# Self-attention loop of a fused Perceiver layer: GpSimd computes 1/std ahead of its residual additions, the w1 load in two parts, other VectorE orders at the stage ends

**Profile.** How to read it: one execution, slowest core, us unless ns; L and a number is a source line. 1 busy time by engine, 2 the same in 40 slices (tenths; PEclk the granted TensorE clock), 3 DMA queues, 4 the chain that set the end, 5 groups by cost and what they waited for, 6 DMA issues and landing times.

```text
span 1712.1 us, 37206 instructions
## 1 busy us (share of the span) xinstructions
PE 1594.3 (93%) x15244; PEld 1324.4 (77%) x15244; DVE 1144.0 (67%) x1542; ACT 623.4 (36%) x1607; POOL 219.9 (13%) x300
## 2 busy tenths in 40 slices
PE   5899999999999999688988989988799999999999
PEld 4678778888888887567777868878578888888887
DVE  3677777777777778856677677677785556545633
ACT  2655555555555555454222222222212222222221
POOL 1001011000000001310100100100132022202200
PEclk9999999999999999889989999999899999999999
DMA  6144444444444445553232333233521112112110
GB/s 222 38 112 120 112 115 114 118 121 125 116 110 110 110 110 174 185 187 75 70 86 80 79 88 81 75 89 76 138 62 54 52 43 74 49 38 60 38 36 25
DMA packets 138736, 161.39 MB, mean 94 GB/s; under 512 B 13984, under 2 KB 104224, under 8 KB 137376
## 3 DMA queue, kind: packets, MB, share of 16 engines
q1 hardware_dynamic: 138512, 156.11, 32.9%
q10 hardware_dynamic: 144, 4.19, 0.6%
HBM read 67.97 MB, written 25.17 MB: 54 GB/s over the span
## 4 chain that ended last, share of the span: by engine, by line
PE 64%; DVE 16%; DMA 7%; issue 4%; SPq 4%; ACT 3%; POOL 2%; DVEq 0%; POOLq 0%; ACTq 0%
PE project L351 30%; PE project L1387 14%; PE scores L1858 3%; PE scores L1856 3%; PE project L1858 3%; PE project L1856 3%; PE scores L810 3%; SPq L564 2%; DMA x<-self_residual 2%; DVE row_sum L540 2%; PE attended_t L829 2%; DVE self_probs L545 2%; DVE self_probs_blocks L556 2%; DMA cross_probs_t<-cross_scores_probs 1%; POOL self_residual L484 1%
## 5 line engine op out<-in xcount | busy, mean ns | idle before, releaser
L1387 PE MATMUL project<-ff_xt,w_ternary 128*128 128x512 f32 x1024 | 254.8, 391 | 7.7 <-DVE ff_xt L1380 7.7
L1387 PEld LDWEIGHTS project<-ff_xt,w_ternary 128*128 128x128 f32 x1024 | 193.3, 189 | 48.4 <-DVE ff_xt L1380 8.2
L1397 ACT ACTIVATE hidden<-project,b_sb 128x512 f32<-128x512 f32 x128 | 88.2, 689 | 344.2 <-PE project L1387 344.2
L994 ACT ACTIVATE cross_scores_probs<-cross_scores_probs,exp_bias,logit_scale 128x128 f32<-128x128 f32 x256 | 123.0, 482 | 140.7 <-DVE exp_bias L1128 140.7
L351 PE MATMUL project<-self_xt_hi,self_w_hi 128*128 128x256 f32 x512 | 147.6, 288 | 3.4 <-DVE self_w_lo L411 2.4
L351 PE MATMUL project<-self_xt_lo,self_w_hi 128*128 128x256 f32 x512 | 145.8, 285 | 0.0
L351 PE MATMUL project<-self_xt_hi,self_w_lo 128*128 128x256 f32 x512 | 145.6, 284 | 0.0
L994 ACT ACTIVATE cross_probs<-cross_scores,exp_bias,logit_scale 128x128 f32<-128x128 f32 x256 | 122.8, 485 | 6.7 <-DVE exp_bias L1128 6.6
L351 PE MATMUL project<-ctx_hi,cross_w_hi 128*128 128x512 f32 x256 | 105.4, 412 | 16.2 <-DVE ctx_lo L1153 16.2
L351 PE MATMUL project<-cross_w_hi,ctx_hi 128*128 128x512 f32 x256 | 105.5, 412 | 0.0
L351 PE MATMUL project<-self_w_hi,self_at_hi 128*128 128x512 f32 x124 | 59.9, 483 | 47.3 <-DVE self_at_lo L1687 43.2
(11 more groups left out here) (173 smaller groups left out, 3932.1 us busy)
## 6 DMA issues: line engine op xcount, KB each, us to landing
ctx_raw<-in_ctx SPq DMA_DIRECT2D x64, 256.0 KB, 3.8
cross_probs_t<-cross_scores_probs SPq DMA_DIRECT2D x128, 128.0 KB, 2.6
cross_probs_t<-cross_scores SPq DMA_DIRECT2D x128, 128.0 KB, 2.7
self_probs_t<-self_probs_blocks SPq DMA_DIRECT2D x128, 128.0 KB, 2.7
cross_xt_raw<-in_x_t SPq DMA_DIRECT2D x64, 128.0 KB, 2.5
cross_x<-in_x SPq DMA_DIRECT2D x32, 256.0 KB, 3.0
x<-cross_x SPq DMA_DIRECT2D x32, 256.0 KB, 2.8
self_x<-x SPq DMA_DIRECT2D x32, 256.0 KB, 2.8
```

The lines of the kernel that those rows point to most:

```text
L994: last = nc.scalar.activation(c_p[buf][:, cols], c_s[buf][:, cols], ACT.Exp, bias=exp_bias[:, buf, g:g + 1], scale=logit_scale[:, parity(u ...
L1387: last = nc.tensor.matmul(PJ[m % 2][:], w1_q[:, c, cols], x_t[parity(v)][:, c].rearrange("p n a r -> p (n a r)"), start=(c == 0 and x_t is ...
L1397: nc.scalar.activation(h_raw[:, m % 2, :], PJ[m % 2][:], ACT.Relu, bias=b1_sb[:, m:m + 1]).then_inc(h_relu, 1)
```

**Old kernel.**

- median of 3 runs: 1710.09 us (1710.08 to 1712.54)
- the profiled execution: 1713.89 us, its span 1712.1 us
- TensorE busy (matmul): 1594.3 us, 93%
- VectorE busy: 1144.0 us, 67%
- ScalarE busy: 623.4 us, 36%
- GpSimd busy: 219.9 us, 13%
- mean granted TensorE clock: 0.975 of full
- stages in the span: cross to about 735 us, self to about 1250 us, then feed forward

**Computes.**

```python
# x (64, 64, 512), ctx (64, 512, 512), 16 heads of 32, float32
x = x + xattn(layernorm(x), ctx, ctx, mask)       # cross attention, mask True = excluded
x = x + attn(layernorm(x), Wq, bq, ..., Wo, bo)   # self attention, 64 keys per batch
x = x + ffn(layernorm(x), W1, b1, W2, b2)         # 512 -> 2048 -> 512

def attn(x):
    Q, K, V = (split(x @ W.T + b) for W, b in ((Wq, bq), (Wk, bk), (Wv, bv)))
    w = softmax(Q @ K.T / sqrt(32))               # the top 64 of 64 keys: all of them
    return merge(w @ V) @ Wo.T + bo
def ffn(x):                                       # quantize: ternary, threshold from mean |W|
    return relu(x @ quantize(W1).T + b1) @ quantize(W2).T + b2
```

**Modification.** In the self loop GpSimd makes `rstd` of unit u+2 first and the residual additions of unit u+1 behind it. The w1 load is issued in two parts: 14 of 16 row tiles (the part that lies over buffers no longer in use) at the start of the last cross step, the rest where the whole was. In the last cross step VectorE subtracts the low part of the attended values of tile 0 before it divides for q = 2. At the end of the self stage both transposes and both gathers of the first feed-forward unit move into the last step but one (with the free `self_x` buffer as a second place for the blocks and a semaphore per half), the statistics move behind the softmax, and both splits come before the last divisions.

```diff
 # self_pool
             def step(u, kind):
+                if kind == "full":
+                    rstd_of(e, G.agg, G.eps, G.rstd, later(u, 2), NT, P)
                 if kind != "last":
                     self_residuals(e, later(u, 1))
-                if kind == "full":
-                    rstd_of(e, G.agg, G.eps, G.rstd, later(u, 2), NT, P)
 # cross_act, last_step (W1_EARLY = 14)
                 self_qk_out(u, "K0")
+                e.dma_start(w_raw[:, 0, 0:W1_EARLY].rearrange("p k n -> p (k n)"),
+                            w1[:, 0:512 * W1_EARLY]).then_inc(fw_in[0], 16)
                 exponentials(u, 1)
...
                 e.wait_ge(C.stored[0], 16 * K.nt * K.units // 2)
-                e.dma_start(w_raw[:, 0].rearrange("p k n -> p (k n)"), w1).then_inc(fw_in[0], 16)
+                e.dma_start(w_raw[:, 0, W1_EARLY:FC].rearrange("p k n -> p (k n)"),
+                            w1[:, 512 * W1_EARLY:]).then_inc(fw_in[0], 16)
 # cross_dve, last_step
                 maxima(u, 3)
+                if K.nt == 2:
+                    a_lo(u, 0)
                 divide(u, 2)
                 probs_blocks(u, 2)
-                if K.nt == 2:
-                    a_lo(u, 0)
 # first feed-forward unit: second place for the blocks, a semaphore per half
+        def ff_blocks(v, n):
+            return sx[:, 0].rearrange("p t d -> p (t d)") if is_unit(v, 0) and n else f_ln_t[:]
...
-            wait(e, f_ln_in, total(v, 128, 64 * n))
-            ln_blocks(fxn[n][:], f_ln_t[:]).then_inc(f_ln_t_done, 1)
+            if is_unit(v, 0) and n:
+                e.wait_ge(G.res, NT * (S_UNITS - 1))
+            else:
+                wait(e, f_ln_in[1 - n], total(v, 64, 64 * n))
+            ln_blocks(fxn[n][:], ff_blocks(v, n)).then_inc(f_ln_t_done, 1)
 # self_sync
-                if kind == "last":
-                    ff_ln_gather(e, F_FIRST, 1)
...
                 if kind == "last_but_one":
-                    ff_ln_gather(e, F_FIRST, 0)
+                    for n in range(2):
+                        ff_ln_gather(e, F_FIRST, n)
 # self_act, last_step
                 ff_x_hi(e, F_FIRST, 0)
+                ff_x_hi(e, F_FIRST, 1)
                 self_exponentials(e, u, 1)
-                ff_x_hi(e, F_FIRST, 1)
 # self_dve, last_step
                 self_maxima(e, u, 1)
-                ff_ln_transpose(e, F_FIRST, 1)
+                ff_x_lo(e, F_FIRST, 0)
+                ff_x_lo(e, F_FIRST, 1)
                 self_divide(e, u, 0)
                 self_probs_blocks(e, u, 0)
-                ff_x_lo(e, F_FIRST, 0)
                 residual(later(u, -1), 1, "last_but_one")
-                ff_x_lo(e, F_FIRST, 1)
 # self_dve, last_but_one_step
                 self_maxima(e, u, 1)
+                self_divide(e, u, 1)
+                self_probs_blocks(e, u, 1)
+                a_lo(u, 0)
                 ff_ln_statistics(e, F_FIRST)
                 e.wait_ge(f_stats, FT)
                 ff_ln_aggregate(e)
-                self_divide(e, u, 1)
-                self_probs_blocks(e, u, 1)
-                a_lo(u, 0)
                 self_maxima(e, last, 0)
-                for t in range(FT):
-                    ff_ln_normalise(e, F_FIRST, t)
-                ff_ln_transpose(e, F_FIRST, 0)
+                for n in range(2):
+                    for t in range(2 * n, 2 * n + 2):
+                        ff_ln_normalise(e, F_FIRST, t)
+                    ff_ln_transpose(e, F_FIRST, n)
+                a_lo(u, 1)
                 values_out(None, last, 0)
                 residual(u, 0, "last_but_one")
                 values_out(None, last, 1)
-                a_lo(u, 1)
```

More of the change, by code:

```diff
@@ L331, in build @@
             sem("f_stats"), sem("f_agg"), sem("f_eps"), sem("f_rstd"), sem("f_xn"), sem("f_res"))
-        f_ln_t_done, f_ln_in = sem("f_ln_t_done"), sem("f_ln_in")
+        f_ln_t_done, f_ln_in = sem("f_ln_t_done"), sems("f_ln_in")
         fxt_hi_ready, fxt_lo_ready = sem("fxt_hi_ready"), sem("fxt_lo_ready")
@@ L614, in build @@
         CROSS_FILLER, PE_FILLER = 0, 0
+        W1_EARLY = 14
         class Cross:
@@ L1361, in ff_ln_normalise @@
                                     ALU.subtract, ALU.mult).then_inc(f_xn, 1)
+        def ff_blocks(v, n):
+            return sx[:, 0].rearrange("p t d -> p (t d)") if is_unit(v, 0) and n else f_ln_t[:]
         def ff_ln_transpose(e, v, n):
             wait(e, f_xn, total(v, FT, 2 * n + 2))
-            wait(e, f_ln_in, total(v, 128, 64 * n))
-            ln_blocks(fxn[n][:], f_ln_t[:]).then_inc(f_ln_t_done, 1)
+            if is_unit(v, 0) and n:
[3 more added lines that the diff above has]
+            ln_blocks(fxn[n][:], ff_blocks(v, n)).then_inc(f_ln_t_done, 1)
         def ff_ln_gather(e, v, n):
             wait(e, f_ln_t_done, total(v, 2, n + 1))
-            ln_gather(e, fxn[n][:], f_ln_t, f_ln_in)
+            ln_gather(e, fxn[n][:], ff_blocks(v, n), f_ln_in[n])
         fx_chunks = [xn[:].rearrange("p t (a c r) -> p c (t a) r", a=4, r=32) for xn in fxn]
         def ff_x_hi(e, v, n):
-            wait(e, f_ln_in, total(v, 128, 64 * n + 64))
+            wait(e, f_ln_in[n], total(v, 64, 64))
             nc.scalar.activation(fxt_hi[parity(v)][:, :, n], fx_chunks[n], ACT.Copy).then_inc(fxt_hi_ready, 1)
@@ L1635, in magnitudes @@
                 if first == 0:
-                    e.wait_ge(fw_in[w], 16)
+                    e.wait_ge(fw_in[w], (32, 16)[w])
                 for n in range(first, last):
```

**Estimate beforehand.** A chain through GpSimd's late rstd was taken to set the 32 us self unit, with TensorE the next bound. Loop 51 us, cross end 5 and self end 4, summed as 60: 1710 - 60 = 1650 us, range 1636 to 1667.

**After the run.** Run time went down by 4.2%.

The changed kernel took 1639.74 us (median of 4 runs, 1637.37 to 1641.74) against 1710.99 us: a ratio of 0.9582, 95% interval 0.9566 to 0.9599, that is 71 us less. It lies inside the range 1636 to 1667 us, 10 us under the forecast of 1650.

What follows compares the result with a forecast made beforehand.

Steps and rivals of the forecast that it cites:

- a chain, not a full engine: Self loop: store wait, additions (2.53 us), then rstd on GpSimd hold VectorE 5.4 us a unit; unit takes 32 us.
- The bound that follows, TensorE: Self loop: TensorE becomes the bound at 28.1 us a unit, 3.9 us less; over thirteen units about 51 us.
- 0.8 us for small waits: Self loop: TensorE waits left in each unit beside its 27.3 us of work, perhaps 0.8 us.
- The waits that the change took from TensorE: Self loop: 3.01 us at the start of O and 1.22 us at its last product, 4.2 us together, both go.
- The end of the cross stage: Cross stage end: earlier w1 frees the probability gather for which TensorE waited 8.7 us; counted as 5 us less.
- The forecast's fear: Cross stage end: the earlier w1 load meets the two gathers before the one it frees; 5 us gain counted.
- The end of the self stage: Self stage end: the 7.7 us split wait shrinks, but the last division comes 2.4 us later; 4 us less.
- The way to a slower kernel: Self loop: gathers delayed over 10 us each and a second chain hold it at 32 us, about 1715 us; slower 0.02.

**Why the prediction was right, and 10 us too high.**

**The main cause is the place of rstd in GpSimd's step.** The forecast said that a chain, not a full engine, set the 32 us of a self unit: GpSimd waited for the store of an older unit, did two additions (2.5 us), and only then made rstd, for which VectorE stood 5.4 us in each unit, so that the low part of the attended values reached TensorE late. That held. With this reorder alone the kernel took 1650.45 instead of 1710.64 us; with everything of the change but it, 1704.54 us. In the loop the wait of VectorE for rstd went from 64.3 us (12 units) to nothing and that of TensorE for the low part from 34.9 to 2.9 us. GpSimd was busy for 13% of the span before and for 13% after: its load never mattered, only what stood in front of its 1.5 us of rstd.

**Both things in front of rstd counted, about half each.** With the store wait left in front and only the additions taken out of the way (and kept off VectorE's normalisation), the unit fell from 32.0 to 29.5 us and the kernel took 31 us less; with the store out of the way too, the unit was 27.4 us and the gain 59 us. There TensorE's own work ends the gain, so the store's share is what that bound left of it. The forecast didn't separate the two, and didn't need to.

**The bound that follows, TensorE, was named rightly and sized too high.** The forecast took 27.3 us of TensorE work a unit and added 0.8 us for small waits, 28.1 us, and counted thirteen units that win 3.9 us each: 51 us. Measured, a unit takes 27.35 us, 26.9 us of it work and 0.44 us idle, and the loop, up to TensorE's last product of probabilities and values in it, shrank by 60.7 us in the traces (the whole kernel took 59 us less with the reorder alone).

Three sizes were off. The 27.3 us had been read in a stretch of 32.00 us, while that unit is 31.69 us long and holds 26.99 us of work. The 0.8 us for small waits was nearly twice what is left. And one unit from the middle can't show the first ones: GpSimd's additions came 35.14, 33.95 and 32.99 us apart there, and 28.66, 27.69 and 27.74 us after the change, so these three won 18.0 us, and the nine behind them 42.4 us, 4.7 us each. The thirteenth unit lies behind that product, in the stage end.

The waits that the change took from TensorE were read from one unit as well, as 4.2 us; from 780 to 1170 us they were 34.9 us for the low part and 5.9 us for gathered probabilities, 3.4 us a unit. That VectorE's gain covered them held all the same.

**The granted clock was not the lever.** Before, single units had a mean clock between 0.89 and 1.00, and from the fourth unit on all were 31.6 to 32.5 us long (GpSimd's additions): 31.69 and 32.27 us at 1.00, 31.64 to 32.15 us at 0.95, 32.45 us at 0.89. With a chain of other engines in charge, TensorE's clock cost at most 0.8 us of a unit there. After the change the loop ran at 1.00 from 790 us on, as the forecast had assumed. The unit of before at 0.89, and a stretch at 0.95 (windows view):
```profile
1073.22:1105.67 32.45, 28.92 (x395) 24.92 (x394) 23.49 (x30) 6.82 (x12) 4.13 (x6) 0.89 0.31 81
1040.00:1072.00 32.00, 29.02 (x404) 25.25 (x404) 23.58 (x30) 7.89 (x14) 4.14 (x6) 0.95 0.31 81
```
TensorE is busy for 29.0 us in the second and for 27.3 us in the 32 us at full clock beside it; the idle time takes up the difference.

**The end of the cross stage** was put at 5 us. Done alone, its two edits took 4.2 us off (interval 2.6 to 5.8 us). In the traces of before and after that stretch is 7.6 us shorter; with the two edits alone it is 5.3 us shorter, with the new order of GpSimd alone 0.7 us. TensorE's wait for a probability gather fell from 8.7 to 3.8 us. The forecast's fear, that an earlier w1 load would hold up the gathers ahead of it, shows as no wait of TensorE. Why that gather still comes 3.8 us late was not tried, and neither was each of the two edits by itself.

**The end of the self stage** was put at 4 us, from a 7.7 us wait of TensorE for the split feed-forward input. The changed kernel without this part was 3.5 us slower (the intervals of the two ratios overlap). In the traces, from TensorE's last values product of the loop to the last residual addition, the stretch has 76.3 us before, 73.6 us with GpSimd's new order alone, 73.3 us in the changed kernel without this part and 69.6 us with it: 3.7 us from this part, and 2.7 us from the new order, which reaches into the stage end. The wait of 7.7 us became 4.7 us, and a new one came behind it:
```profile
PE attended_t L1528 <- DMA self_probs_t<-self_probs_blocks: 5.4, 1, 5.4
PE project L1399 <- DVE ff_xt L1392: 4.7, 1, 4.7
```
It stands in place of waits for the low part of the attended values, 4.8 us without this part and 0.8 us with it. The splits now stand ahead of the division, so the probabilities are gathered later; that this makes the new wait is likely from the order of the steps, and was not tried by itself.

**The way to a slower kernel** that the forecast named, a second chain that would hold the loop at 32 us, didn't come: VectorE works 23.7 us of the 27.35 us, and TensorE is idle for 0.44 us.

**What to carry to other kernels.**

An engine with little work can set the pace of all others when its program holds something urgent behind something that waits: read what stands in front of each of its results, and put what others wait for first. The gain is bounded by the next limit in the same unit, so cut the stretch from which that limit's work is read at the unit's own ends, and look at the first units of the loop one by one. To share a gain out between stages, set the marks on the engine that carries the time: a mark on an engine whose wait went away moves by that wait. When GpSimd's bulk work is moved, look at what VectorE does in the same microseconds: here it cost nothing beside a transpose and a reduction, and 0.95 us or more beside a normalisation or a multiply.

**What the runs showed of the hardware.**

A VectorE operation can stand for as long as a GpSimd instruction on SBUF runs. In unit 0 of the changed kernel, GpSimd and VectorE:
```profile
739.71 4.53 POOL L411 TENSOR_TENSOR self_w_lo<-self_w_raw,self_w_hi 128x2048 fp32r<-128x2048 f32 x1 [2.50 <-ACT self_w_hi L405]
```
```profile
740.20 5.12 DVE L545 TENSOR_TENSOR self_probs<-self_probs,row_scale 128x1024 f32<-128x1024 f32 x1
```
The multiply takes 1.22 us elsewhere; here it took 5.12 us, from 0.5 us after GpSimd's subtraction began to 1.1 us after it ended, and TensorE then waited 6.8 us for the low part. Before the change no multiply of this line took over 1.23 us:
```profile
748.06 1.23 DVE L545 TENSOR_TENSOR self_probs<-self_probs,row_scale 128x1024 f32<-128x1024 f32 x1
```
```profile
748.88 4.81 POOL L411 TENSOR_TENSOR self_w_lo<-self_w_raw,self_w_hi 128x2048 fp32r<-128x2048 f32 x1 [5.18 <-ACT self_w_hi L405]
```
There the multiply starts 0.8 us ahead of the subtraction and keeps its time, and the subtraction takes 4.81 instead of 4.53 us. The collision comes with the new order: with the reorder alone the multiply took 5.15 us, and with rstd between the store wait and the additions 5.07 us, but with the additions held back until the normalisations were done 1.22 us. In unit 0 the additions (734.50 us) fall beside the two normalisations, which take 2.30 us together instead of 1.00, and the multiply behind them slides from just ahead of the subtraction to just behind its start. By the sums it cost about 1 us: TensorE's waits for operands came to 7.9 us there (739 to 765 us) and to 6.8 us in that unit before (740 to 772 us), mostly for the subtraction and a gather.

In the loop, with rstd made between the store wait and the additions, the second normalisation took 1.50 instead of 0.55 us beside GpSimd's additions, and 0.55 us again once those were held back; that was worth 12 us over the kernel. In the changed loop the same additions (935.06 to 937.62 us) fall beside the transpose and the sum, and the multiply starts just behind them:
```profile
934.98 1.25 DVE L431 STREAM_TRANSPOSE self_blocks_t<-self_x_norm 128x1024 f32<-128x1024 f32 x1
936.14 1.18 DVE L540 TENSOR_REDUCE row_sum<-self_probs 128x16 f32<-128x1024 f32 x1
...
937.65 1.22 DVE L545 TENSOR_TENSOR self_probs<-self_probs,row_scale 128x1024 f32<-128x1024 f32 x1
```
Their 1.25 and 1.18 us are what the two take elsewhere, so the additions cost nothing there. The Trainium skill, "SBUF — State Buffer", section "Who interferes with whom", says that GpSimd shares a port pair with VectorE as an exclusive lock, that VectorE operations with two SBUF inputs and tensor_scalar in its two-port modes contend for it, and that tensor_reduce on this chip never does. The traces agree on the multiply (5.12 against 1.22 us) and the reduction (1.18 us beside GpSimd). That the normalisation, a tensor_scalar, ran in a two-port mode no trace here shows; its 1.50 against 0.55 us fits.
